# A decoder block on 8 cores: gated keys and values centred ahead of the scan, projections in two calls, and a new order on every engine

**Profiler page.** How to read it: one execution, slowest core, us unless ns; L and a number is a source line. 1 busy time by engine, 2 the same in 40 slices (tenths; PEclk the granted TensorE clock), 3 DMA queues, 4 the chain that set the end, 5 groups by cost and what they waited for, 6 DMA issues and landing times.

```text
span 141.0 us, 2982 instructions; the slowest of 8 cores (139.2 to 141.0 us)
## 1 busy us (share of the span) xinstructions
PE 131.2 (93%) x999; PEld 101.7 (72%) x999; DVE 107.5 (76%) x295; ACT 77.9 (55%) x172; POOL 42.7 (30%) x83
## 2 busy tenths in 40 slices
PE   6789999999999988877999999999999999999991
PEld 2168896888966554346488868777999888988880
DVE  0549189989989799988889999957668793437892
ACT  3143847995698829997332535867334314545420
POOL 6405001000030400004103410855746436796000
PEclk9999999999999999999999999999999999999998
DMA  4999999940000000000000000000000000001012
GB/s 98 200 265 267 330 331 339 323 159 2 0 0 5 0 0 0 0 0 5 0 0 2 5 0 0 0 7 0 5 0 2 0 2 5 0 0 42 0 37 74
DMA packets 3678, 8.83 MB, mean 63 GB/s; under 512 B 560, under 2 KB 2224, under 8 KB 3664
## 3 DMA queue, kind: packets, MB, share of 16 engines
q1 hardware_dynamic: 3376, 8.41, 19.8%
q10 hardware_dynamic: 288, 0.23, 0.6%
HBM read 8.12 MB, written 0.52 MB: 61 GB/s over the span
## 4 chain that ended last, share of the span: by engine, by line
PE 81%; DVE 8%; issue 2%; ACT 2%; DMA 2%; POOL 1%; DVEq 0%; POOLq 0%
PE bank_a L892 13%; PE bank_b L892 13%; PE bank_c L1226 10%; PE bank_a L922 6%; PE bank_d L922 4%; PE bank_b L922 3%; PE bank_d L1226 3%; PE bank_b L1074 3%; PE bank_c L986 3%; PE bank_d L958 3%; PE bank_c L922 2%; PE bank_a L958 2%; DMA x_in<-in_x 2%; DVE mx L1640 2%; PE bank_a L1127 2%
## 5 line engine op out<-in xcount | busy, mean ns | idle before, releaser
L447 POOL TENSOR_TENSOR work<-work 128x256 f16<-128x256 f32 x23 | 16.4, 716 | 23.9 <-ACT work L718 23.4
L1226 PE MATMUL bank_c<-wfd_h,work 128*128 128x256 f16 x84 | 17.7, 273 | 0.0
L718 ACT ACTIVATE work<-work 128x256 f16<-128x256 f32 x27 | 11.1, 413 | 10.8 <-PE bank_d L1226 3.6
L440 POOL TENSOR_TENSOR work<-work 128x256 f32<-128x256 f32 x17 | 12.1, 729 | 6.0 <-ACT work L702 5.9
L1734 DVE SCALAR_TENSOR_TENSOR work<-work,bank_b 128x256 f32<-128x256 f32 x14 | 5.8, 414 | 6.8 <-ACT work L711 6.8
L892 PE MATMUL bank_b<-work,wfg_h 128*128 128x256 f16 x56 | 10.7, 273 | 0.2
L892 PE MATMUL bank_a<-work,wfu_h 128*128 128x256 f16 x56 | 10.7, 273 | 0.0
L892 PE MATMUL bank_a<-work,wfg_h 128*128 128x256 f16 x56 | 10.7, 272 | 0.0
L892 PE MATMUL bank_b<-work,wfu_h 128*128 128x256 f16 x56 | 10.5, 273 | 0.0
L711 ACT ACTIVATE work<-bank_a 128x256 f32<-128x256 f32 x14 | 5.3, 382 | 8.4 <-PE bank_a L892 8.4
L1435 DVE SCALAR_TENSOR_TENSOR work<-work,table 128x252 f32<-128x252 f32 (+2 forms) x12 | 5.5, 472 | 5.3 <-ACT work L569 3.5
(11 more groups left out here) (217 smaller groups left out, 370.8 us busy)
## 6 DMA issues: line engine op xcount, KB each, us to landing
stage<-in_wfg SPq DMA_DIRECT2D x2, 896.0 KB, 13.5
stage<-in_wfu SPq DMA_DIRECT2D x2, 896.0 KB, 15.4
stage<-in_wfd SPq DMA_DIRECT2D x2, 896.0 KB, 15.1
wqkv<-in_wqkv SPq DMA_DIRECT2D x2, 256.0 KB, 6.0
out_y<-x SPq DMA_DIRECT2D x4, 128.0 KB, 1.8
x_in<-in_x SPq DMA_DIRECT2D x3, 128.0 KB, 6.6
wgate<-in_wgate SPq DMA_DIRECT2D x1, 272.0 KB, 7.7
wqkv<-in_wqkv SPq DMA_DIRECT2D x2, 128.0 KB, 4.0
```

The costliest lines, as they stand in the source:

```text
L440: pool.tensor_tensor(ff_w[k % 2][i], src, wx[i], ALU.mult).then_inc(weighted.sem, 1)
L447: pool.tensor_tensor(hid_l[k % 2][i], hidden(i, k), hid_h[k % 2][i], ALU.subtract).then_inc(hid_low.sem, 1)
L718: act.activation(hid_h[k % 2][i], hidden(i, k), ACT.Copy).then_inc(hid_high.sem, 1)
L1226: ins = pe.matmul(down_columns(i, t), h[k % 2][i][:, tile(t)], w[:, k, :], start=first and (t == 0 or i == BLOCKS - 1), stop=last, skip_gr ...
```

**Starting point.**

| | before |
|---|---|
| median of 3 runs | 142.75 us |
| the profiled execution, its own time | 142.74 us |
| its span (cores 139.2 to 141.0) | 141.0 us |
| PE (TensorE) busy | 131.2 us (93%), x999 |
| DVE (VectorE) busy | 107.5 us (76%), x295 |
| ACT (ScalarE) busy | 77.9 us (55%), x172 |
| POOL (GpSimd) busy | 42.7 us (30%), x83 |
| granted TensorE clock, mean of each core | 0.988 to 1.000 |
| `warm` products L1026 | bank_d x14, bank_c x8, bank_a x5; 5.8, 3.0 and 1.9 us |
| POOL L403, epsilon of the layer norms | x12, 2.6 us |
| POOL L405, the power of minus a half | x12, 7.2 us |

**Computes.**

```python
# x: (64, 64, 256); 8 sequences of 64 tokens per core
# 1. a gated recurrence
h = layernorm(x);  xc = silu(causal_conv4(h))
q, k, v = l2norm(h @ Wq.T), l2norm(h @ Wk.T), h @ Wv.T      # norms over heads of 16
b = sigmoid(xc @ Wig.T + b_ig) * k * v
mem = scan(m[t] = sigmoid(xc @ Wg.T + b_g) * m[t-1] + b[t])
out = group_norm(group_norm(mem) * q)                       # each over a head of 16
x = x + (out * sigmoid(xc @ Wog.T + b_og)) @ Wo.T
# 2. attention of layernorm(x) over ctx (keys = values), 32 query heads of 8, 8 key heads
x = x + cross_attention(layernorm(x), ctx)
# 3. eight experts (176 wide) with group-limited top 2, and a shared one (352 wide)
x = x + routed_experts(layernorm(x)) + shared_expert(layernorm(x))
```

**Modification.**

- The product with the centring matrix is applied to gate * key * value ahead of the scan (`center_keys`), not to the scan's result (`center_mem`); since the decay is one for a head, the result is the same. ScalarE takes it out of PSUM (`keep_keys`), the squares are taken straight from the scan's result, and `keep_mem` is gone, its scale moved into `scale_mem`.
- Scan, its input, squares, sums, the scaling of the memory and of the output go chunk by chunk.
- A projection (`across`) is now a call for each half of its inner dimension, so that other calls can stand between.
- The sums of the keys' and of the queries' squares are separate calls; the queries' go to `bank_c`.
- The epsilon of the layer norms is added by VectorE, and GpSimd keeps only the power.
- The identity is made on GpSimd and no longer taken from the table; ScalarE asks for the table ahead of the second tile of x.
- The lists of all four engines are dealt anew. There are 27 `warm` products before and after.

```diff
 # GpSimd
-                pool.wait_ge(*stat[t].at(i, 2))
+                pool.wait_ge(*stat[t].at(i, 3))
...
-                pool.tensor_scalar(ln[2][i][:, t, :], ln[1][i][:, t, 1:2], 1.0 / scale ** 2, EPS / scale ** 2, ALU.mult, ALU.add).then_inc(done[t].sem, 1)
-                pool.wait_ge(*done[t].at(i, 1))
                 pool.tensor_tensor(ln[2][i][:, t, :], ln[2][i][:, t, :], power[:, :], ALU.pow).then_inc(done[t].sem, 1)
 # ScalarE
-            def mem_squares(i):
+            def keep_keys(i):
                 act.wait_ge(*ctr_ps.at(i, 1))
-                act.activation(both(msq[i]), bank_c[i][:, :], ACT.Square).then_inc(mem_square.sem, 1)
-
-            def keep_mem(i, c):
-
-                act.wait_ge(*ctr_ps.at(i, 1))
-                act.activation(memw[i][:, c, :], bank_c[i][:, c * TOK:(c + 1) * TOK], ACT.Copy,
-                               scale=mn_w[:, c:c + 1]).then_inc(mem_kept.sem, 1)
+                act.activation(both(kvt[i]), bank_c[i][:, :], ACT.Copy, scale=KEY_SCALE).then_inc(keys_kept.sem, 1)
+
+            def mem_squares(i, c):
+                act.wait_ge(*mem_ready.at(i, c + 1))
+                act.activation(msq[i][:, c, :], memt[i][:, c, :], ACT.Square).then_inc(mem_square.sem, 1)
...
+            load_table()
             load_x(0, 1)
-            load_table()
 # TensorE
-            def center_mem(i):
-                pe.wait_ge(*mem_ready.at(i, 1))
+            def center_keys(i):
+                pe.wait_ge(*gated_kv.at(i, 1))
                 for c in range(KC):
-                    ins = centered(bank_c[i], memt[i], c)
+                    ins = pe.matmul(bank_c[i][:, c * TOK:(c + 1) * TOK], center, kvt[i][:, c, :], start=True, stop=True,
+                                    skip_group_check=True)
                 ins.then_inc(ctr_ps.sem, 1)
...
+            def sum_queries(i):
+
+                pe.wait_ge(*keys_kept.at(i, 1))
+                pe.wait_ge(*q_square.at(i, 1))
+                head_sums(bank_c[i][:, 0:TT * HEADS], qsq[i]).then_inc(q_sums.sem, 1)
 # TensorE, the order from the output of block 0's recurrence to its first scores
             warm_out(0, 1)
+            warm_keys(1, 1)
+            center_keys(1)
             spread_out(0)
-            warm_scan(1, 1)
+            spread_keys(1)
+            sum_queries(1)
+            project_out(0)
             turn_keys(1)
-            warm_keys(1, 1)
-            spread_keys(1)
             warm_queries(0, 1)
-            project_out(0)
-            center_mem(1)
             warm_queries(0, 1)
-            warm_gate(0, 1)
-            sum_mem(1)
+            sum_mem(1, 0)
+            sum_mem(1, 1)
+            project_og(1, 0)
             turn_queries(0, 0)
 # VectorE
-            def scan(i):
-                dve.wait_ge(*b_ready.at(i, 1))
+            def scan(i, c):
+                dve.wait_ge(*b_ready.at(i, c + 1))
                 dve.wait_ge(*decay_ready.at(i, 1))
-                dve.tensor_tensor_scan(both(memt[i]), at[i][:, :, :, :].rearrange("p c b s -> p (c b s)"), both(kvt[i]), 0.0, ALU.mult,
-                                       ALU.add).then_inc(mem_ready.sem, 1)
+                dve.tensor_tensor_scan(memt[i][:, c, :], at[i][:, c, :, :].rearrange("p b s -> p (b s)"), kvt[i][:, c, :], 0.0,
+                                       ALU.mult, ALU.add).then_inc(mem_ready.sem, 1)
...
+            def norm_eps(i, t, ln, stat, scale):
+
+                dve.wait_ge(*stat[t].at(i, 2))
+                dve.tensor_scalar(ln[2][i][:, t, :], ln[1][i][:, t, 1:2], 1.0 / scale ** 2, EPS / scale ** 2, ALU.mult,
+                                  ALU.add).then_inc(stat[t].sem, 1)
 # VectorE, the order of block 1's memory roots among block 0's maxima
-            mem_root(1, 0)
             mem_root(1, 1)
+            mem_root(1, 2)
+            query_eps(1)
+            mem_root(1, 3)
+            mem_root(1, 4)
             norm2_apply(0, 1)
-            mem_root(1, 2)
+            mem_root(1, 5)
+            queries_low(0, 0)
+            maxima(0, 0)
+            maxima(0, 1)
+            mem_root(1, 6)
             queries_again(0, 0)
-            mem_root(1, 3)
-            maxima(0, 0)
-            mem_root(1, 4)
-            maxima(0, 1)
-            queries_low(0, 0)
```

More of the change, by code:

```diff
@@ L180, in build @@
         msq, osq = (shaped(part(0, 512), by_chunk, c=KC) for _ in range(2))
-        memw, outw = (shaped(part(512, 512), by_chunk, c=KC) for _ in range(2))
+        outw = shaped(part(512, 512), by_chunk, c=KC)
         memt, og = (shaped(part(1024, 512), by_chunk, c=KC) for _ in range(2))
@@ L224, in build @@
         y_stored = plain("y_stored")
-        ln1_stat, ln1_rstd = ([signal(f"ln1_{m}{t}", 2) for t in range(TT)] for m in ("stat", "rstd"))
+        ln1_stat, ln1_rstd = ([signal(f"ln1_{m}{t}", per) for t in range(TT)] for m, per in (("stat", 3), ("rstd", 1)))
         xn_ready = signal("xn_ready", TT)
@@ L252, in build @@
         kt_ps, kt_kept, k_masked, k_again = signal("kt_ps"), signal("kt_kept"), signal("k_masked"), signal("k_again")
-        ln2_stat, ln2_rstd = ([signal(f"ln2_{m}{t}", 2) for t in range(TT)] for m in ("stat", "rstd"))
+        ln2_stat, ln2_rstd = ([signal(f"ln2_{m}{t}", per) for t in range(TT)] for m, per in (("stat", 3), ("rstd", 1)))
         xq_ready = signal("xq_ready", TT)
@@ L260, in build @@
         att_ps, att_norm, x2_ready = signal("att_ps", TT), signal("att_norm", 3 * TT), signal("x2_ready", TT)
-        ln3_stat, ln3_rstd = ([signal(f"ln3_{m}{t}", 2) for t in range(TT)] for m in ("stat", "rstd"))
+        ln3_stat, ln3_rstd = ([signal(f"ln3_{m}{t}", per) for t in range(TT)] for m, per in (("stat", 3), ("rstd", 1)))
         hn_ready = signal("hn_ready", TT)
@@ L450, in _ @@
             pool.memset(idle[:, :], 0.0).then_inc(filled, 1)
+            pool.wait_ge(filled, 1)
+            pool.affine_select(ident, idle[:, 0:P], [[-1, P]], ALU.not_equal, 1.0, 0, 1).then_inc(ident_ready, 1)
             pool.memset(power[:, :], -0.5).then_inc(filled, 1)
@@ L742, in _ @@
             input_gate(0, 1)
+            conv_activation(1, 0)
+            weight_high(0)
             decay_gate(0, 0)
             decay_gate(0, 1)
-            weight_high(0)
+            keep_keys(0)
             weight_high(1)
+            keys_transposed(0)
             weight_high(2)
[L748 to L751, removed]
+            mem_squares(0, 0)
+            conv_activation(1, 1)
+            mem_squares(0, 1)
+            query_squares(1)
+            keys_values(1)
+            key_squares(1)
+            keep_queries(1)
+            input_gate(1, 0)
+            input_gate(1, 1)
             weight_high(3)
             weight_high(4)
[L754 to L757, removed]
-            weight_high(5)
[L759 to L763, removed]
+            out_squares(0, 0)
+            decay_gate(1, 0)
+            router_high()
+            out_squares(0, 1)
+            decay_gate(1, 1)
+            weight_high(5)
+            weight_high(6)
             keep_out(0, 0)
             keep_out(0, 1)
[L766 to L769, removed]
             output_gate(0, 0)
@@ L792, in _ @@
             maxima_transposed(0, 1)
+            weight_high(8)
+            exps(0, 4)
             values_out(0, 0)
-            exps(0, 4)
             exps(0, 5)
+            exps(0, 6)
             values_out(0, 1)
-            exps(0, 6)
+            exps(0, 7)
             values_out(0, 2)
-            exps(0, 7)
-            keys_again(1)
[L801 to L806, removed]
+            values_out(0, 3)
+            output_gate(1, 0)
+            output_gate(1, 1)
+            keep_out(1, 0)
+            out_squares(1, 0)
+            out_squares(1, 1)
+            keep_out(1, 1)
+            keys_again(1)
             h_transposed(0)
@@ L814, in _ @@
             expert_tanh(0, 3)
+            weight_high(9)
             queries_high(1, 0)
@@ L905, in turned @@
                 return ins
-            def turn_x(i):
-                for t in range(TT):
-                    pe.wait_ge(*xn_ready.at(i, t + 1))
-                    if t == 0:
-                        pe.wait_ge(consts_ready, 1)
-                    ins = turned(xn[i], bank_a[i], t)
-                ins.then_inc(xt_ps.sem, 1)
-            def across(out, w, x, i, ready, loaded=()):
-                for k in range(KC):
-                    pe.wait_ge(*ready.at(i, k + 1))
-                    for n in loaded[k:k + 1]:
-                        pe.wait_ge(early_loaded[n], 16)
-                    for c in range(KC):
-                        ins = pe.matmul(out[:, c * TOK:(c + 1) * TOK], w[:, k, tile(c)], x[i][:, k, :], start=k == 0 and c == 0,
-                                        stop=k == KC - 1, skip_group_check=True)
-                return ins
@@ L954, in head_sums, with turn_x, across @@
-            def head_sums(out, sq, onto=False):
-                for t in range(TT):
-                    for c in range(KC):
+            def turn_x(i, t):
```

(171 more changed lines are left out.)

540 lines of the change are left out of this document (260 added, 280 removed).

**Effect.** New time over old: 1.0167, so slower.

The changed kernel takes 144.84 us (median of four runs, 144.26 to 145.55) against 142.71 us before: a ratio of 1.0167, 95% interval 1.0101 to 1.0233. It is slower by 2.1 us, outside the range that was given, and a gain had been forecast.

A forecast was written before the change was run, and what follows sets the result against it. TensorE was taken to bound the kernel, with 3.3 us idle from 50 to 70 us. Gains of 1.5 us (block 1's chain) and 1.0 us (waits), less 0.8 us for VectorE, gave 142.75 - 1.7 = 141.0 us, range 138.6 to 143.4 us.

The forecast's parts named there:

- What it takes away is latency: Block 1's chain from scan to memory roots: centring ahead of the scan and chunked squares and sums save some 1.5 us.
- The same holds for block 0 ... so it gives little.: Block 0's chain shortens likewise, but TensorE has block 1's projections to do there, so little gain; no size given.
- 1.0 us from TensorE's waits: Waits for the maxima (0.8 us) and the attention's values (1.3 us) shrink, giving back 1.0 us together.
- 0.8 us for VectorE: Loss ahead of the experts: about half of an estimated 1.5 us VectorE gains from split scans, scalings and twelve epsilons.
- The strongest way to end slower: Full VectorE delays maxima and block 0's third norm, and the experts' new order opens TensorE waits: 1.5 us more, 144.3 us.
- the step that what TensorE does in the experts costs the same: From 80 to 90 us TensorE is always busy, and its work there is the same before and after.

**Why the prediction was wrong.**

**The main cause.** The changed kernel is 2.1 us slower (144.84 against 142.71 us), and not 1.7 us faster, because TensorE runs at the lower level of its clock in two places, at its first projections and in block 0's attention, where the new order makes this cost more than the old one did, and the slowest of eight cores sets the time. With the two loads of the start put back alone the kernel took 144.5 us (mean of 144.41 and 144.61 us), and with TensorE's wait in block 0's attention filled with five products of zeros alone 143.85 us. With both it took 142.21 us, against 142.65 us of the kernel before, run beside it; that number is one undisturbed execution of four, in the others cores ran at a clock of about 0.82. How the 2.1 us divide between the two places isn't clear of noise: the intervals of the ratios to the kernel before overlap (1.0101 to 1.0233 for the change, 1.0104 to 1.0170 for the first repair, 1.0074 to 1.0169 for the second). A third part, 0.64 us in block 0's attention, is on every core at either start, and no run took it away.

- **The start, which the prediction put at nothing.** ScalarE now asks for the constants ahead of the second tile of x. The tile's statistics begin at 4.61 to 5.62 us instead of 3.72 to 4.68 us, TensorE idles for up to 1.5 us, and on seven of eight cores eight matmuls of the value projection then take 3.66 to 3.78 us; the eighth needs 1.99 us and finished in 138.4 us, against 140.9 to 142.5 us of the others. In the kernel before, the exchange of the loads alone cost 0.8 us (143.44 us).
- **"What it takes away is latency", 1.5 us in block 1's chain.** The chain did shorten: from the end of the scan to the first root it took 44.92 to 47.89 us before, 2.97 us, and 45.67 to 47.50 us after, 1.83 us, so 1.1 us less. But the stretch it lies in, from block 0's first mixer residual (VectorE adds the recurrence's output to x) to the first division of its attention, became longer, 17.85 us for 17.21 us. After the change the chain of work that ended last passes there through block 0's norm, its queries and its maxima, and not through the sums of block 1. So the 1.1 us were no gain.
- **"The same holds for block 0 ... so it gives little."** This step failed the other way: with the first projections at the full rate, the stretch from the value projection to the mixer residual took 34.2 us instead of 36.0 us. This 1.8 us is the gain of the change. It isn't had by a core whose first projections run at half the rate (35.9 to 36.9 us), while the old order took 36.0 us at either rate on most cores, and 36.5 to 36.8 us on three of eight. Once, on a core of the kernel with the loads put back, the full rate gave only 35.3 us; there TensorE waited 1.42 us for the weights of a gate.
- **1.0 us from TensorE's waits.** The wait for the values fell from 1.3 to 0.5 us. For the maxima the prediction counted one wait of 0.8 us; with the two smaller ones it was 1.5 us, and it is 1.5 us after. TensorE's idle time from 50 to 70 us stayed at 3.3 us. It only moved: the waits now lie closer together, with about 1.5 us idle in the worst 3 us of the stretch instead of about 1.0 us, and the longest is 1.1 us instead of 0.8 us. Behind them the clock falls on some cores for 6.8 us, and the stretch took 20.4 to 20.7 us for 17.85 us (18.4 us on one core of the kernel with thirteen products at the start, where the fall lasted 3.4 us); in the kernel before it fell on one of eight cores, for 3.4 us, and cost 0.9 us. In three of the changed kernel's four executions the slowest core had a mean clock of 0.964; in every trace of a variant where a core had 0.964, the fall in this stretch was there. With the wait lengthened, seven of eight cores fell; with it filled, none of the twelve that could be read.
- **0.8 us for VectorE.** Mis-sized: it became busier by 3.3 us, not by about 1.5 us. How much of that makes the 0.64 us of the middle stretch (17.85 - 17.21) stays open. It isn't the place of two of VectorE's calls, the low halves of the queries and the product of block 1's memory with its queries; with them as before the first maximum came 0.4 us earlier, and the stretch took 17.99 us at the full clock.
- **The strongest way to end slower** was named as VectorE's fullness and new waits in the experts. The first is at most 0.64 us; the maxima did come later, the first 4.76 us behind the residual instead of 4.41 us. The second did not occur: from the first division to the end both kernels take 78.7 us, so the step that what TensorE does in the experts costs the same was right. That the named 144.3 us lies near the measured time is luck, since most of the loss came another way.

What stays open besides: with the wait filled and the table first, one core in each of two untraced executions still had a mean clock of 0.976. It may lie at the start, as in the kernel before with the table first, where on a core of 0.976 the clock was at 0.50 from about 8 to 15 us and the middle stretch took the unchanged 17.21 us. For the same reason not each of the nine records of 0.976 or less in the changed kernel need be a fall in the middle.

**What to carry to other kernels.**

Before a schedule is made tighter, look at which stretches of it run at the lower level of TensorE's clock and on how many cores. Here a slow first projection cost nothing while the chain ran beside it on VectorE and ScalarE, and 1.7 us once the chain passed through TensorE, and the slowest of eight cores decides. Add up all the waits for one cause, and not the longest alone. Read a trace core by core, not only the slowest one; here one core at 138.4 us among seven around 141.7 us told where the time was. When the order of loads is touched, check when the first two tiles of data arrive, since an exchange of two lines cost 0.8 us by itself.

**What the runs showed of the hardware.**

- Two waits of TensorE of 1.06 and 0.47 us, with a little work between them, were enough for the granted clock to fall to 0.50 for 6.8 us on three of eight cores in one profiled execution, and on none of eight in another; with two waits that summed to 1.9 us it fell on seven of eight. In the kernel before, waits of 0.8 and 0.3 us were enough for a fall of 3.4 us on one core of eight. The same program on other cores of the same execution kept 1.00. The Trainium skill, "TensorE: Matmul & The Clock Gate", section "What's actually happening", says that the gate's measuring is not aligned with the kernel, so that the point of change differs from run to run; the spread over the cores agrees.
- Some executions ran with cores at a granted clock of 0.80 to 0.83, and how often that happened went with the start. With four products of zeros more there it was nine of nine executions of the changed kernel and six of ten of the kernel before. With the start as it was, it was none of 15 with the table loaded first (the changed kernel, the kernel before with the loads exchanged, and the wait filled alone), two of 33 of the kernel before, and seven of 12 of the changed kernel with the second tile of x first (two of four, two of four with the two calls moved, three of four with five products in the attention). So the repair that gave 142.21 us took 160 us in three of four executions. The five products in the attention aren't what brings it on by themselves: with the table first none of four had it. Why the start matters stays open.
- The Trainium skill, "TensorE: Matmul & The Clock Gate", section "Seeing it yourself", names a peak-current limiter that takes a whole die to 13/16 of the clock when a third core of it runs dense matmuls. The level agrees (0.81 from about 12 us on in the traces), but the extent doesn't, and the measurement decides: here cores 2 and 3 fell while cores 0 and 1 of the same die stayed at 0.988:

```profile
core 0: 140.4 us, clock 0.988
core 1: 140.3 us, clock 0.988
core 2: 158.0 us, clock 0.826
core 3: 158.6 us, clock 0.826
```

These are the cores of the kernel with the wait filled and the loads put back, in an execution that took 160.38 us.
